# Adding the high expert parts by accumulating DMAs of GpSimd's queue in a gated attention and mixture-of-experts kernel

**Profile.** The page is one execution under the profiler, slowest core; times in us unless marked ns, Lnnn a source line. Parts: engine busy times, 40 slices in busy tenths (PEclk is TensorE's granted clock), DMA queues, the critical chain, the costliest instruction groups (busy, mean ns, idle before and its releaser), DMA issues.

```text
span 249.3 us, 5060 instructions
## 1 busy us (share of the span) xinstructions
PE 218.9 (88%) x1345; PEld 189.7 (76%) x1345; DVE 159.6 (64%) x495; ACT 125.1 (50%) x314; POOL 120.8 (48%) x181
## 2 busy tenths in 40 slices
PE   0788999999979999999999999999999999999200
PEld 0567788888869897888987888888888988888100
DVE  1548655569768697887884765656565565654743
ACT  2165877777454424465332555646465655555100
POOL 1958876443668787777100233334343434343700
PEclk9999999999999999999999999999999999999855
DMA  5899910000012324333242333333324232109595
GB/s 182 255 406 407 401 73 0 3 0 3 0 43 85 111 106 146 112 111 108 80 117 63 85 114 101 100 117 91 117 87 129 85 108 75 46 28 290 190 326 241
DMA packets 17970, 32.04 MB, mean 128 GB/s; under 512 B 3014, under 2 KB 9291, under 8 KB 17944
## 3 DMA queue, kind: packets, MB, share of 16 engines
q1 hardware_dynamic: 13584, 20.58, 26.3%
q0 software_dynamic: 3408, 8.46, 9.1%
q10 hardware_dynamic: 952, 2.68, 2.7%
HBM read 19.95 MB, written 12.67 MB: 131 GB/s over the span
## 4 chain that ended last, share of the span: by engine, by line
PE 49%; POOL 7%; DMA 6%; issue 5%; DVE 2%; SPq 1%; ACT 0%; POOLq 0%
PE bank L877 43%; POOL rows L385 5%; DMA high_buf<-parts 3%; PE bank L1049 3%; PE bank L1069 3%; DMA parts<-y_out,dst 3%; SPq L283 1%; DVE acc L657 1%; POOL ew_lo L234 1%; DVE acc L864 0%; DVE m_xt_lo L594 0%; DVE act L646 0%; DVE act_lo L594 0%; POOL low_first L352 0%; POOL wsm L354 0%
## 5 line engine op out<-in xcount | busy, mean ns | idle before, releaser
L410 POOL DMA_INDIRECT parts<-y_out,dst x39 | 39.8, 1020 | 76.9 <-DVE dst L821 73.5
L827 DVE TENSOR_TENSOR act<-act,bank 128x256 f32<-128x256 f32 x39 | 16.4, 421 | 38.3 <-ACT act L547 38.3
L385 POOL DMA_INDIRECT rows<-hrows,slot x32 | 33.1, 1034 | 10.7 <-issue 10.7
L547 ACT ACTIVATE act<-bank 128x256 f32<-128x256 f32 x39 | 14.9, 383 | 37.8 <-PE bank L877 37.0
L877 PE MATMUL bank<-ew_hi,m_xt_hi 128*128 x78 | 30.9, 396 | 0.6 <-DVE m_xt_lo L594 0.6
L877 PE MATMUL bank<-ew_lo,m_xt_hi 128*128 x78 | 30.7, 394 | 0.0
L877 PE MATMUL bank<-ew_hi,m_xt_lo 128*128 x78 | 30.6, 393 | 0.0
L877 PE MATMUL bank<-ht_hi,sw_hi 128*128 128x512 f32 x64 | 25.7, 402 | 0.6 <-DVE act L646 0.5
L877 PE MATMUL bank<-ew_hi,act_hi 128*128 x78 | 25.1, 322 | 0.1
L877 PE MATMUL bank<-ht_lo,sw_hi 128*128 128x512 f32 x64 | 25.1, 392 | 0.0
L877 PE MATMUL bank<-ht_hi,sw_lo 128*128 128x512 f32 x64 | 25.0, 390 | 0.0
(11 more groups left out here) (145 smaller groups left out, 577.9 us busy)
## 6 DMA issues: line engine op xcount, KB each, us to landing
ew_raw<-in_chunks SPq DMA_DIRECT2D x12, 512.0 KB, 10.7
hrows<-rows SPq DMA_DIRECT2D x39, 130.0 KB, 2.2
acc<-in_x SPq DMA_DIRECT2D x8, 256.0 KB, 4.6
low_buf<-parts SPq DMA_DIRECT2D x4, 512.0 KB, 6.0
high_buf<-parts SPq DMA_DIRECT2D x4, 512.0 KB, 6.6
out<-acc ACTq DMA_DIRECT2D x4, 512.0 KB, 4.5
sw_raw<-in_chunks SPq DMA_DIRECT2D x3, 512.0 KB, 8.2
rows<-pad_rows SPq DMA_DIRECT2D x9, 130.0 KB, 2.0
```

Of the source, the lines that this page charges most:

```text
L385: pool.indirect_dma_start(out=rows, out_offset=bass.IndirectOffsetOnAxis(ap=slot[:, h, k, i:i + 1], axis=0), in_=hrows[:, HT * h + i, :], ...
L410: pool.indirect_dma_start(out=parts, out_offset=bass.IndirectOffsetOnAxis(ap=dst[:, t:t + 1], axis=0), in_=y_out[:, t % SLOTS, :], in_offs ...
L547: a.activation(act[:, p, 0:I], M_H[p][:, 0:I], ACT.Silu).then_inc(s["m_sil"], 1)
L827: TT(act[:, p, 0:I], act[:, p, 0:I], M_H[p][:, I:2 * I], ALU.mult).then_inc(s["m_prod"], 1)
```

**Old kernel.**

| what | before |
|---|---|
| time, median of 3 runs | 251.92 us (249.58 to 252.84) |
| time of the profiled execution | 251.06 us |
| its span | 249.3 us |
| PE busy | 218.9 us (88%) |
| DVE busy | 159.6 us (64%) |
| ACT busy | 125.1 us (50%) |
| POOL busy | 120.8 us (48%) |

**Task.**

```python
x = x + tanh(g_xattn) * xattn(layernorm(x), ctx, mask, W, b)      # x: (2, 1024, 256), float32
h = layernorm(x)                                                   # (2048 tokens, 256)
top_logits, top_idx = top_k(h @ w_router, 2)                       # 2 of 8 experts for each token
scores = softmax(top_logits)
moe = sum over the token's two experts e of
        scores[e] * (silu(proj) * gate) @ fc2_w[e],  (proj, gate) = split(h @ fc1_w[e])
shared = (silu(h @ gate_w) * (h @ up_w)) @ down_w
out = x + tanh(g_ffn) * (moe + shared)
```

**Patch.** The buffer `high_buf`, SyncE's four reads into it and VectorE's four additions from it are gone. GpSimd, after its 39 scatters, waits for the same counts and issues four DMAs that read the high parts and add them to `acc` in SBUF. Between the waits it multiplies four columns of a small constant tile by themselves. Each DMA waits for the low addition of its quarter, and ScalarE's queue stores a quarter when its accumulating DMA has landed.

```diff
-        high_buf = at_byte("high_buf", [P, NT, D], F32, ht_lo_at)
...
             after(sp, "dn_ps", UNITS)
-            for part, landed, buf in ((0, low_in, low_buf), (1, high_in, high_buf)):
-                least = (TOK if part == 0 else 2 * TOK) // P // SLOTS
-                n = [sp.value_load(turns_n[0:1, part, p:p + 1], min_val=16 * least, max_val=16 * N_TILES)
-                     for p in range(SLOTS)]
-                for p in range(SLOTS):
-                    sp.wait_ge(part_out[p], n[p])
-                for g in range(NS):
-                    b, t = g // (NS // B), ST * (g % (NS // B))
-                    sp.dma_start(buf[:, ST * g:ST * g + ST, :], parts_v[part, b, :, t:t + ST, :])\
-                        .then_inc(landed[g], 16)
+            least = TOK // P // SLOTS
+            n = [sp.value_load(turns_n[0:1, 0, p:p + 1], min_val=16 * least, max_val=16 * N_TILES) for p in range(SLOTS)]
+            for p in range(SLOTS):
+                sp.wait_ge(part_out[p], n[p])
+            for g in range(NS):
+                b, t = g // (NS // B), ST * (g % (NS // B))
+                sp.dma_start(low_buf[:, ST * g:ST * g + ST, :], parts_v[0, b, :, t:t + ST, :]).then_inc(low_in[g], 16)
...
                 ).then_inc(part_out[t % SLOTS], 16)
+            least = 2 * TOK // P // SLOTS
+            n = [pool.value_load(turns_n[0:1, 1, p:p + 1], min_val=16 * least, max_val=16 * N_TILES) for p in range(SLOTS)]
+            for p in range(SLOTS):
+                pool.wait_ge(part_out[p], n[p])
+                pool.tensor_tensor(out=half[:, p:p + 1], in0=half[:, p:p + 1], in1=half[:, p:p + 1], op=ALU.mult)
+            for g in range(NS):
+                b, t = g // (NS // B), ST * (g % (NS // B))
+                after(pool, "low_added", g + 1)
+                pool.dma_start(acc[:, ST * g:ST * g + ST, :], parts_v[1, b, :, t:t + ST, :], accum_op=ALU.add)\
+                    .then_inc(high_in[g], 16)
...
             for g in range(NS):
-                after(a, "done", g + 1)
+                a.wait_ge(high_in[g], 16)
                 b, t = g // (NS // B), ST * (g % (NS // B))
                 a.dma_start(out_v[b, :, t:t + ST, :], acc[:, ST * g:ST * g + ST, :]).then_inc(s["outs"], 16)
...
-            for g in range(NS):
-                sl = slice(ST * g, ST * g + ST)
-                v.wait_ge(high_in[g], 16)
-                after(v, "low_added", g + 1)
-                TT(acc[:, sl, :], acc[:, sl, :], high_buf[:, sl, :], ALU.add).then_inc(s["done"], 1)
```

More of the change, by code:

```diff
@@ L192, in build @@
             xT_ps xT_h xT_l h1_ps m_sil m_prod aT_ps aT_h aT_l y2_ps y_sb dst_t dst_f w_f
-            low_added done outs""".split()
+            low_added outs""".split()
         s = {n: sem(n) for n in names}
```

**Outcome.** New time over old: 1.0339, so slower.

The kernel after the change takes 260.39 us (median of 10 runs, 259.76 to 261.71) against 252.59 us before (median of 10 runs). The medians differ by 7.8 us, a quotient of 1.031. The ratio that is estimated from the single runs is 1.0339, with a 95% interval of 1.0301 to 1.0377: slower. The ratios given with the experiments are such estimates too, and so not exactly quotients of the medians.

A forecast was written before the change was run, and what follows sets the result against it. The prediction took the tail to be bound by transfers: -1.2 us addition, +4.2 us start, +3.3 to +6.5 us transfer give +6.3 to +9.5 on 251.9 us. It took +7.5, likeliest 259.5 us, range 254.5 to 267.

The forecast's parts named there:

- 0.4 that the stores might hide: Tail: the stores start later and overlap three of the four additions, hiding a little; +7.5 us taken from +6.3 to +9.5.
- The tail is bound by transfers.: After TensorE's last matmul, transfers bound the kernel: last high read lands at 243.9 us, last store ends at 249.3 us.
- The addition that is removed gives 1.2 us back.: Tail: VectorE's addition after the last high read lands leaves the path, -1.2 us.
- The start moves by 4.2 us.: Tail: behind GpSimd's scatters, the first bytes of the high parts move near 237.9 instead of 233.7 us.
- Each issue may take about 1 us to prepare.: GpSimd's accumulating DMAs in the tail: about 1 us per issue, by the scatter's length, from issue at about 236.9 us.
- The addition reads the accumulator too, half to all of a doubling, 3.3 to 6.5 us.: Tail transfer of the high parts: 6.5 us grows to at worst 13.0 us, with some overlap, +3.3 to +6.5 us.
- The forecast's check: Tail before: 6.5 us of reads plus 3.8 us for three stores taken as the 10.5 us from first issue to last landing.
- The way to "not slower": Tail: additions move bytes as fast as plain reads, leaving +3 us, 255 us; within 2% had chance 0.24.

**Why the prediction was right, and which terms were off.**

The kernel became 7.8 us slower (260.39 against 252.59 us), and the cause is twofold. The bytes of the high parts start 5.2 us later, mostly since GpSimd can issue their DMAs only behind its own scatters, and they take 4.5 us longer to move, since each byte that a DMA adds to the accumulator occupies the DMA engines 1.7 times as long as a byte that SyncE's queue reads (11.1 against 6.6 us of the 16 engines for all 2.1 MB). Counted from the last matmul, against a second profile of the unchanged kernel: the first bytes go from 1.9 to 7.1 us, the time from them to the last landing from 8.8 to 13.3 us, and the rest to the end from 5.2 to 3.6 us. With the numbers unrounded that is 5.2 + 4.5 - 1.7 = 8.0 us in the trace, for 7.8 us measured. Against the first profile of the unchanged kernel it is 4.8 + 3.7 - 1.8 = 6.7 us, so the trace gives the sum to about 1 us, and a single term no better.

The forecast was 7.5 us more, from -1.2 for the removed addition, +4.2 for the start and +3.3 to +6.5 for the transfer, less 0.4 that the stores might hide. The later start and the longer transfer hold in kind. That the sum came within 0.3 us is partly luck: the start was put 1 us too short, and the other two terms together, with the middle of the range, 0.9 us too long.

- **"The tail is bound by transfers."** This held. In the kernel after the 16 DMA engines had a mean busy share of 1.05 from 246.0 to 255.3 us, in the kernel before 0.93 from 237.2 to 243.9 us.
- **"The addition that is removed gives 1.2 us back."** This was not shown by itself. The rest to the end shrank by 1.7 us. But with plain copies, in which VectorE's high additions are gone too, that rest was 5.4 us, as with the additions, and the kernel took 257.63 us, against 257.10 us with GpSimd reading and VectorE adding. So where the transfers are plain, leaving the addition out gained nothing that can be seen. Why the rest is short only with accumulating DMAs stays open; it may be that their slower bytes leave the stores more time beside them.
- **"The start moves by 4.2 us."** The forecast put the first issue 3.6 us later, and its bytes another 1 us behind it where it gave SyncE 0.4 us. The issue moved by 4.4 us by the second profile of before, and 4.0 us by the first. Its bytes followed 1.7 us after it, where SyncE's followed after 0.9 us. So this term was mis-sized: 5.2 us (4.8 by the first profile). That a late start costs time was shown in the kernel before: holding SyncE's reads until GpSimd was through moved them by 5.1 us and made it 4.3 us slower (256.24 against 251.98 us, 2.2 to 7.3 by the interval).
- **"Each issue may take about 1 us to prepare."** Only the first one counts, and its bytes came 1.7 us after its start with the addition and 1.3 us without. The later ones started 0.6 us apart either way. The records of accumulating issues are longer (0.99 to 1.90 us, against about 0.55 us for a plain one), but they overlap, so their length is no cost in the sum.
- **"The addition reads the accumulator too, half to all of a doubling, 3.3 to 6.5 us."** The size held: 4.5 us by the second profile of before, 3.7 us by the first. In a stretch of 5 us the queue moved 0.70 MB adding and 1.21 MB copying, both at 80% of the engines, a factor of 1.7; the median packet of 4 KB took 0.33 us in place of 0.16 us. From first issue to last landing it took 15.0 us with the addition and 11.2 us with plain copies. The forecast's check, 6.5 us of reads and 3.8 us of stores for the time from first issue to last landing, gives 10.3 us where 10.6 us were seen, and about 0.9 us of those passed before any byte moved; so the shares add up only roughly.
- **The way to "not slower": bytes at the rate of plain reads, and 255 us.** Its condition did not come true, and its price was too low as well: with plain copies in the same place the kernel still took 257.6 us, and with GpSimd reading and VectorE adding 257.1 us. With the late start alone it took 256.2 us.

The fine print of the start was not foreseen. While VectorE did its low additions (4.6 us), GpSimd's scatters took 1.95 us in place of 0.97 us. With those additions cut to four columns the scatters all took 0.97 us, yet the first DMA still went out 5.5 us after the last matmul, and the kernel took 260.8 us: the last scatter then waited 1.0 us for its tile, and a gap of 1.6 us before the multiplications, mostly four register loads, came to light. So the long scatters are shown, but they are not by themselves what set the late start. Putting the DMAs ahead of the last two scatters gained only 1.7 us of start, since GpSimd's four multiplications then ran beside those additions and took 2.54 us in place of 0.63 us, and nothing that the medians can show (260.0 us). Whether a start 4 us earlier would give its full length back to accumulating DMAs stays open.

A page of the Trainium skill bears on the long scatters: "SBUF — State Buffer", section "SBUF: two separate sides", has VectorE and GpSimd share one pair of ports, which is held for a whole instruction, by VectorE also when it has two inputs in SBUF and GpSimd's operation reads SBUF. By that rule GpSimd should wait for the additions of 1.2 us one at a time. The trace agrees: a scatter went from 0.97 to 1.95 us, and a multiplication of 0.19 us took up to 1.18 us, only while those additions ran, and the two long multiplications ended at 236.42 and 237.55 us, where two of the additions ended at 236.37 and 237.51 us.

A second page bears on the addition in memory: "DMA: Bandwidth & Descriptors", section "Rules for kernel authors", says that an accumulate reads its destination and writes it later. No run here shows the reads of the accumulator one by one; the factor of 1.7 for a byte would fit if they cost engine time, but that they are the reason is argued and not shown.

**What to carry to other kernels.**

Moving an addition from an idle engine into the DMA can save at most the length of its last piece, here 1.2 us, when the earlier pieces were hidden behind transfers; with plain transfers (257.63 us without the additions, 257.10 us with them) not even that was seen. It is paid in the resource that binds: here DMA time, at 1.7 times a plain byte. And a DMA of GpSimd's queue starts when GpSimd's program gets there, so look at what stands in front of it, here scatters that another queue did not have to wait for; the wait values and the preparation stand there too.

**What the runs showed of the hardware.**

- Bytes that a DMA adds into SBUF occupied the DMA engines 1.7 times as long as plain ones (0.70 against 1.21 MB in 5 us at 80% of the engines); the median packet of 4 KB took 0.33 against 0.16 us.
- From the start of an issue to its first bytes it took 1.7 us for GpSimd's accumulating DMA, 1.3 us for its plain one and 0.9 us for SyncE's.
- The record of an accumulating DMA of 512 KB on GpSimd was 0.99 to 1.90 us long, that of a plain one of the same shape 0.54 to 0.62 us. The accumulating records overlap: four of them started within 1.8 us and were through after 3.71 us; the plain ones were through after 2.24 us.
- Two profiles of the same kernel differed by 2 us in where the last matmul ended. Eight matmuls at 11.3 us took 1.99 us in one and 3.74 us in the other. The first record of the full TensorE clock began at 10.0 us in one and at 14.9 us in the other, and the other alone had a stretch of 3.4 us at half clock, at 62.7 us. The granted clock of the view reads 1.00 from 11.3 to 16 us in both, also where no record had begun.
- The same kernel measured against itself came out at a ratio of 1.0064.
